# Two VectorE copies written as maxima over an axis of length one, with new fixed instruction orders

**Trace summary.** How to read it: one execution, slowest core, us unless ns; L and a number is a source line. 1 busy time by engine, 2 the same in 40 slices (tenths; PEclk the granted TensorE clock), 3 DMA queues, 4 the chain that set the end, 5 groups by cost and what they waited for, 6 DMA issues and landing times.

```text
span 1054.6 us, 30577 instructions; the slowest of 8 cores (1050.0 to 1054.6 us)
## 1 busy us (share of the span) xinstructions
PE 946.3 (90%) x11104; PEld 717.3 (68%) x11104; DVE 826.0 (78%) x2053; ACT 842.9 (80%) x1936; POOL 487.6 (46%) x463
## 2 busy tenths in 40 slices
PE   5799999999999999999857779999999999999995
PEld 3577777767777777677644557777777777777674
DVE  4988888888988888889624587887877978878782
ACT  3689889898988988989832378888888889888884
POOL 7455545545545545545400244444544544454330
PEclk9999999999999999999988789999989999999896
DMA  8400220230040040022200040040220220400100
GB/s 248 112 11 2 61 63 1 50 74 2 23 102 2 2 112 12 2 64 60 81 1 1 1 117 7 8 116 2 61 63 2 62 62 2 117 7 2 17 7 8
DMA packets 67411, 46.10 MB, mean 44 GB/s; under 512 B 52032, under 2 KB 55872, under 8 KB 67136
## 3 DMA queue, kind: packets, MB, share of 16 engines
q1 hardware_dynamic: 67264, 44.15, 16.3%
HBM read 37.67 MB, written 0.18 MB: 36 GB/s over the span
## 4 chain that ended last, share of the span: by engine, by line
PE 63%; ACT 12%; DVE 12%; issue 11%; POOL 1%; DVEq 0%; DMA 0%; ACTq 0%; POOLq 0%; SPq 0%
PE psum L567 12%; PE psum L607 6%; PE psum L428 6%; PE psum L438 5%; PE psum L594 5%; PE psum L489 4%; PE psum L651 4%; PE psum L492 3%; PE psum L490 3%; ACT squares L868 3%; PE psum L678 2%; ACT band L847 2%; PE psum L523 2%; DVE q_terms L1136 2%; PE psum L525 1%
## 5 line engine op out<-in xcount | busy, mean ns | idle before, releaser
L1375 POOL TENSOR_TENSOR probs<-probs,inv_sum 128x512 f32<-128x512 f32 (+1 forms) x96 | 89.8, 935 | 331.8 <-DVE inv_sum L1095 331.8
L567 PE MATMUL psum<-khat,q_rotated 128*32 128x256 f32 x2608 | 167.0, 386 | 11.5 <-issue 11.5
L1383 POOL TENSOR_TENSOR k_rotated<-k_terms 128x512 f32<-128x512 f32 (+2 forms) x96 | 107.0, 1115 | 75.2 <-DVE k_terms L1136 75.2
L489 PE MATMUL psum<-xs,wqk_split 128*128 128x256 f32 (+2 forms) x384 | 124.5, 324 | 18.3 <-ACT xs L794 9.1
L1390 POOL TENSOR_TENSOR q_rotated<-q_terms 128x512 f32<-128x512 f32 (+2 forms) x96 | 106.9, 1114 | 69.3 <-DVE q_terms L1136 69.0
L567 PEld LDWEIGHTS psum<-khat,q_rotated 128*32 128x32 f32 x2608 | 82.0, 110 | 69.5 <-issue 28.2
L1136 DVE SCALAR_TENSOR_TENSOR k_terms<-psum,vecs,rotary 128x512 f32<-128x512 f32 (+2 forms) x192 | 118.1, 657 | 2.4 <-ACT squares L868 2.2
L1368 POOL TENSOR_TENSOR probs<-probs,inv_q 128x512 f32<-128x512 f32 (+1 forms) x96 | 89.9, 936 | 64.3 <-DVE probs L1125 63.6
L1136 DVE SCALAR_TENSOR_TENSOR q_terms<-psum,vecs,rotary 128x512 f32<-128x512 f32 (+2 forms) x192 | 118.0, 655 | 0.2 <-issue 0.2
L492 PE MATMUL psum<-xs,wqk_split 128*128 128x256 f32 (+2 forms) x384 | 114.1, 297 | 4.0 <-DVE xs L1056 3.9
L832 ACT ACTIVATE band<-probs_t 32x256 f32<-32x256 f32 (+1 forms) x288 | 109.3, 380 | 9.9 <-DVE probs_t L1104 5.7
(11 more groups left out here) (136 smaller groups left out, 2055.5 us busy)
## 6 DMA issues: line engine op xcount, KB each, us to landing
wqk<-w_qk_dram SPq DMA_DIRECT2D x48, 256.0 KB, 5.3
wv<-w_v_dram SPq DMA_DIRECT2D x12, 512.0 KB, 7.1
wo<-w_o_dram SPq DMA_DIRECT2D x12, 512.0 KB, 4.1
khat<-khat SPq DMA_DIRECT2D x48, 128.0 KB, 3.3
w<-w_dram SPq DMA_DIRECT2D x12, 341.0 KB, 4.8
w<-w_dram SPq DMA_DIRECT2D x12, 192.0 KB, 5.4
rotary<-rot_dram SPq DMA_DIRECT2D x2, 1024.0 KB, 12.8
rotary<-rot_dram SPq DMA_DIRECT2D x1, 2048.0 KB, 7.7
```

The lines of the kernel that those rows point to most:

```text
L489: mm(out, high, xs[:, 0, 0:TOK[n]], start=True, stop=False)
L567: last = mm(bank[WIN * q:WIN * (q + 1), j * width:(j + 1) * width], qr[:, ab, WIN * i:WIN * (i + 1)], khat[:, gw, ab, :, WIN * i:WIN * (i ...
```

**Starting point.**

| what | before |
|---|---|
| median of 3 runs | 1056.54 us (1054.44 to 1081.81) |
| profiled execution: time / span of its slowest core | 1056.42 us / 1054.6 us |
| spans of the 8 cores | 1050.0 to 1054.6 us |
| busy: PE / DVE / ACT / POOL | 946.3 / 826.0 / 842.9 / 487.6 us |
| chain that ended last | PE 63%, ACT 12%, DVE 12%, issue 11%, POOL 1% |
| `place_keys` on DVE (L1177) | 192 copies, 43.4 + 15.4 + 17.1 us |
| `place_own` on DVE (L1187) | 96 copies, 20.6 + 5.0 us |

**Task.**

```python
for i in range(6):                                   # DEPTH; DIM 128, 16 heads of 64, window 32
    x = attn_layer(shift_tokens(x), Wqkv[i], q_scale[i], k_scale[i], Wo[i]) + x
    x = ffn_layer(shift_tokens(x), ln_g[i], ln_b[i], W1[i], b1[i], W2[i], b2[i]) + x
...
def attn_layer(x, Wqkv, qs, ksc, Wo):                # per head
    q = l2norm(q) * qs;  k = l2norm(k) * ksc
    q = q * cos * scale + rotate_half(q) * sin * scale
    k = k * cos * inv + rotate_half(k) * sin * inv
    out = local_attention(q, k, v)                   # own window of 32 and the one before it
    return out @ Wo
...
x = x + 0.5 * ffn_stack(layernorm(x))                # the six layers above
x = x + attention(layernorm(x))                      # one full attention, D 128
x = x + 0.5 * ffn_stack(layernorm(x))                # the six layers again
```

**Change tried.** The two copies of VectorE are written as a maximum over an added last axis of length one, so the values are the same. The `body` orders of all engines are replaced; most of them are the old cycle with its start at another place (so `emit` runs over one more step at each end) and with some neighbours exchanged.

```diff
-            for n in range(steps.start - 2, steps.stop + 3):
+            for n in range(steps.start - 3, steps.stop + 4):
                 body(n, GROUPS * n, unit, step)
...
             def place_keys(w):
...
-                    last = v.tensor_copy(khat[rows, gw, :, h, WIN:WIN + TOK[m]], k_normed[rows, :, 0:TOK[m]])
+                    last = v.reduce_max(khat[rows, gw, :, h, WIN:WIN + TOK[m]], k_normed[rows, :, 0:TOK[m]].unsqueeze(3), AX_X)
                 last.then_inc(keys_set_too, 1)
             def place_own(w):
...
-                    last = v.tensor_copy(band[rows, 0:nj, :, WIN * q:WIN * (q + 1)], probs_t[rows, 0:nj, :, 1, :])
+                    last = v.reduce_max(band[rows, 0:nj, :, WIN * q:WIN * (q + 1)], probs_t[rows, 0:nj, :, 1, :].unsqueeze(4), AX_X)
                 last.then_inc(placed_too, 1)
```

The end of a step's work in TensorE's order, before (the first line ends one step's body, the rest begins the next) and after:

```diff
-                unit(project_heads, u - 1)
-                unit(scores, u + 1)
-                unit(queries, u + 3)
-                step(centre, n - 1)
-                unit(spread_keys, u + 2)
-                step(variance, n - 1)
-                unit(keys, u + 3)
-                unit(heads, u)
-                unit(lengths, u + 3)
...
-                unit(mask_scores, u - 2)
-                step(spread_rstd, n - 2)
-                unit(scores, u - 2)
-                step(gates, n - 2)
-                step(ups, n - 2)
-                step(down, n - 2)
+                unit(scores, u - 3)
+                unit(project_heads, u - 5)
+                unit(queries, u - 1)
+                step(centre, n - 2)
+                unit(spread_keys, u - 2)
+                unit(mask_scores, u - 2)
+                step(variance, n - 2)
+                unit(keys, u - 1)
+                unit(heads, u - 4)
+                step(spread_rstd, n - 2)
+                unit(lengths, u - 1)
+                unit(scores, u - 2)
+                step(gates, n - 2)
+                step(ups, n - 2)
+                unit(mask_scores, u - 1)
+                step(down, n - 2)
```

More of the change, by code:

```diff
@@ L399, in body @@
             def body(n, u, unit, step):
[L401 to L408, removed]
+                unit(keep_past_keys, u - 8)
+                unit(load_parts, u - 9)
+                unit(load_parts, u - 11)
+                unit(keep_past_keys, u - 3)
+                unit(keep_past_keys, u - 2)
+                unit(load_parts, u - 6)
+                unit(keep_past_keys, u - 5)
+                step(next_rotary, n - 3)
             emit(body, 0)
@@ L682, in body @@
             def body(n, u, unit, step):
+                unit(mask_scores, u - 3)
+                unit(lengths, u - 2)
+                unit(heads, u - 5)
+                unit(scores, u - 3)
[3 more added lines that the diff above has]
+                unit(spread_keys, u - 2)
                 unit(mask_scores, u - 2)
+                step(variance, n - 2)
+                unit(keys, u - 1)
+                unit(heads, u - 4)
                 step(spread_rstd, n - 2)
+                unit(lengths, u - 1)
                 unit(scores, u - 2)
@@ L688, in body @@
                 step(ups, n - 2)
+                unit(mask_scores, u - 1)
                 step(down, n - 2)
-                unit(mask_scores, u - 1)
+                unit(project_heads, u - 4)
                 unit(spread_keys, u - 1)
@@ L694, in body @@
                 unit(some_values, u, 0)
+                unit(mask_scores, u)
+                unit(lengths, u)
                 unit(heads, u - 3)
-                unit(lengths, u)
-                unit(keys, u + 1)
                 unit(scores, u - 1)
                 unit(some_values, u, 1)
+                unit(keys, u + 1)
+                unit(queries, u + 1)
                 unit(spread_keys, u)
-                unit(queries, u + 1)
                 unit(some_values, u + 1, 0)
-                unit(mask_scores, u + 1)
+                unit(keys, u + 2)
+                unit(lengths, u + 1)
                 unit(heads, u - 2)
-                unit(lengths, u + 1)
-                unit(project_heads, u - 4)
-                unit(mask_scores, u)
+                unit(scores, u)
                 unit(project_heads, u - 3)
-                unit(scores, u)
                 unit(queries, u + 2)
                 unit(spread_keys, u + 1)
-                unit(keys, u + 2)
-                unit(heads, u - 1)
+                unit(some_values, u + 1, 1)
                 unit(project_heads, u - 2)
-                unit(lengths, u + 2)
-                unit(some_values, u + 1, 1)
-                unit(project_heads, u - 1)
-                unit(scores, u + 1)
-                unit(queries, u + 3)
-                step(centre, n - 1)
-                unit(spread_keys, u + 2)
-                step(variance, n - 1)
-                unit(keys, u + 3)
-                unit(heads, u)
-                unit(lengths, u + 3)
             layer_norm(0)
@@ L938, in body @@
             def body(n, u, unit, step):
[L940 to L963, removed]
                 step(keep_centred, n - 1)
                 step(square_centred, n - 1)
-                unit(split_weights, u + 3)
                 step(guess_deviations, n - 1)
-                unit(some_values, u + 1, 1)
+                unit(exponentials, u + 1)
                 unit(square_keys, u + 3)
                 unit(square_queries, u + 3)
-                unit(exponentials, u + 1)
+                unit(place_keys, u + 2)
                 unit(save_values, u)
-                unit(place_keys, u + 2)
+                unit(split_weights, u + 3)
+                step(affine, n - 1)
                 unit(guess_lengths, u + 3)
-                step(affine, n - 1)
                 step(gates, n - 1)
@@ L978, in body @@
                 step(next_input, n + 1)
+                unit(exponentials, u + 2)
                 unit(place_past, u + 1)
-                unit(exponentials, u + 2)
                 unit(square_keys, u + 4)
                 unit(square_queries, u + 4)
+                unit(place_keys, u + 3)
                 unit(some_values, u + 4, 0)
-                unit(place_keys, u + 3)
+                unit(split_weights, u + 4)
                 unit(save_values, u + 1)
+                unit(guess_lengths, u + 4)
+                unit(place_own, u + 2)
+                unit(some_values, u + 4, 1)
+                unit(square_keys, u + 5)
+                unit(place_past, u + 2)
+                unit(square_queries, u + 5)
+                unit(exponentials, u + 3)
+                unit(place_keys, u + 4)
+                unit(some_values, u + 5, 0)
+                unit(guess_lengths, u + 5)
+                unit(square_keys, u + 6)
+                unit(save_values, u + 2)
+                unit(split_weights, u + 5)
+                unit(place_own, u + 3)
+                unit(square_queries, u + 6)
+                unit(place_past, u + 3)
+                unit(exponentials, u + 4)
+                unit(place_keys, u + 5)
+                unit(some_values, u + 5, 1)
+                unit(save_values, u + 3)
+                unit(guess_lengths, u + 6)
+                unit(place_own, u + 4)
+                unit(place_past, u + 4)
+                unit(split_weights, u + 6)
             layer_norm(0)
@@ L1258, in body @@
             def body(n, u, unit, step):
+                unit(query_products, u - 3)
+                unit(transpose_probs, u - 5)
+                unit(root_lengths, u - 3)
+                unit(maxima, u - 4)
+                unit(place_own, u - 5)
+                unit(subtract_max, u - 4)
+                unit(normalise_keys, u - 3)
+                unit(queries_by_token, u - 3)
+                unit(place_keys, u - 3)
+                unit(sum_rows, u - 4)
+                unit(clamp_lengths, u - 2)
@@ new lines, in body @@
+                unit(query_products, u - 2)
+                unit(transpose_probs, u - 4)
+                unit(key_products, u - 2)
+                step(residual, n - 2)
+                unit(root_lengths, u - 2)
+                unit(maxima, u - 3)
+                unit(place_own, u - 4)
+                unit(subtract_max, u - 3)
+                unit(normalise_keys, u - 2)
+                unit(place_keys, u - 2)
+                step(root_variances, n - 2)
+                unit(sum_rows, u - 3)
@@ new lines, in body @@
+                unit(query_products, u - 1)
+                step(scale_by_rstd, n - 2)
+                unit(clamp_lengths, u - 1)
+                unit(transpose_probs, u - 3)
+                unit(key_products, u - 1)
+                unit(maxima, u - 2)
+                unit(queries_by_token, u - 2)
+                unit(subtract_max, u - 2)
+                step(hide, n - 2)
+                unit(root_lengths, u - 1)
+                step(finish, n - 2)
+                unit(place_own, u - 3)
@@ L1260, in body @@
+                unit(queries_by_token, u - 1)
+                step(next_low_input, n)
```

(34 more changed lines are left out.)

**Forecast.** The prediction took TensorE to bound the steps, with waits mostly through it. From 1056.5 us it added 12 us for slower VectorE copies and took back 6 us for the new orders: about 1062 us, range 1040 to 1085.

**After the run.** New time over old: 0.9636, so faster.

The changed kernel takes 1017.56 us (median; 1015.98 in its quickest run), against 1056.54 us at first and 1057.06 and 1056.37 us in the runs beside the experiments. The ratio is 0.9636 with a 95% interval of 0.9602 to 0.9669: faster by 3.6%. (Medians are of all runs; the ratios leave out runs in which the cores of one die ran slower at a lower clock, and where every run but one was such, the time of that one is given.)

What follows compares the result with a forecast made beforehand.

Steps and rivals of the forecast that it cites:

- What a maximum takes: VectorE's key copies and own blocks: a maximum runs at the reductions' pace, 683 and 417 ns against copies' 417 and 287 ns.
- some 50 us: VectorE per core: estimated added time of all maxima, including 27.7 us for widest key copies and 9.4 us for wider own blocks.
- A quarter of 50 us, 12 us: Share of VectorE's added time put on the path, since its fixed order moves back what follows a copy; most should vanish.
- The observation that ScalarE's half of the key tile ends later: Key tile: VectorE's keys end at 251.5, ScalarE's half at 254.6, so matmuls wait for ScalarE and most added time vanishes.
- 1056.5 + 12 - 6: Whole kernel: starting time plus 12 us of VectorE's added time less 6 us for the new orders, about 1062 us.
- the gain of the orders, 6 us: All engines' new orders: exchanges of neighbours fill some of TensorE's idle time, taking 6 us back.
- 3 us in 60: TensorE's idle time in a 60 us stretch of either stack, busy for about 57 us.
- The way to the other side: Whole kernel: order search removes 1 us of TensorE idle in some 15 stretches, slower copies wholly hidden; about 1041 us.

**Why the prediction was wrong.**

**The main cause.** The 39 us are the gain of the new orders, and with GpSimd at work it came only with the maxima. With the maxima in both kernels the orders are worth 61.0 us (1078.55 to 1017.56), with copies in both 2.1 us (1057.06 to 1054.99). The new orders let VectorE's copies fall on GpSimd's instructions, where they wait, and a maximum does not wait. In the new orders a wide copy of an own block that met GpSimd took 0.863 us on average, one that did not 0.271 us, a maximum 0.400 us either way; of the widest key copies 95 of 104 met GpSimd, at 0.924 us against 0.417 us. With GpSimd's work cut to 8 columns, copies in the same orders took 1006.72 us and maxima 1011.37 us. So the gain is neither the maxima's by themselves (in the old orders they cost 21.5 us) nor the orders' by themselves: the maxima remove a conflict that the old orders mostly keep clear of, and the new orders use the freedom.

The Trainium skill has this conflict in "SBUF — State Buffer", section "Who interferes with whom": copies on VectorE can enter modes that take the ports it shares with GpSimd, whichever comes first keeps them for its whole instruction and the other waits, and a reduction on trn2 never takes them. The traces agree: all 36 wide copies of own blocks that began inside a GpSimd instruction ended 0.14 or 0.15 us after it, and the maxima took 0.40 us whether they met one or not.

**What a maximum takes: right.** The prediction put it at the pace of the kernel's reductions, 683 ns for 512 elements and 417 ns for 256. It was 661 and 397 ns; the maxima took 45.3 us more than the copies had, all forms together, where some 50 us were forecast.

**How much of that reaches the end: mis-sized where it applies.** A quarter of 50 us, 12 us, was put on the path. In the old orders with maxima it was 21.5 us, where the two instructions' time on VectorE had grown by 46 us. In the new orders, with GpSimd's work cut, maxima in place of copies cost 4.7 us, where VectorE's busy time had grown by 43 us (812.0 to 855.1). The observation that ScalarE's half of the key tile ends later, so that TensorE's matmuls wait for ScalarE, was no guard, and the trace doesn't show that wait: in the kernel before none of TensorE's idle time before those matmuls ends with ScalarE's half, and in the old orders with maxima 3.4 us do. What grew more was TensorE's wait for the products that VectorE's fixed order lists behind the maxima, from 1.4 to 8.2 us.

**The step that failed: the sum, "1056.5 + 12 - 6".** It adds a cost of the maxima and a gain of the orders as if each could be had alone, and it charges the maxima against 417 and 287 ns, the copies' time in the old orders. That time belongs to the place as much as to the copy: in the old orders most copies lay in GpSimd's pauses or grazed them (one pair of key copies sits in a pause of 4.82 us, and 26 of the 104 widest key copies met GpSimd). In the new orders the same copies took 880 and 584 ns, and against those the maxima save VectorE 48.5 us (906.7 to 858.2) instead of costing it 50. The two parts together are worth 59 us more than their separate effects add up to (1076.5 by addition, 1017.6 measured).

**The term that was mis-sized most: the gain of the orders, 6 us.** With the maxima in both kernels it measured 61.0 us. The idle time of TensorE that it was taken from, 3 us in 60, was read about rightly: over 300 us of the first stack it was 18.0 us, 6%. The change halved it to 8.9 us, at a full clock in that stretch. The way to the other side that the prediction named (a third of the idle time filled, slower copies wholly hidden, 1041 us) had the direction and the filling of idle time, but not its size, and neither the conflict with GpSimd nor the clock.

**The clock: not in the sum at all.** In the second stack of the kernel before, the granted clock fell to the lower of its two levels for a few microseconds at nearly every step. Windows of 1 us behind a step's end, before (length, then busy time and count of TensorE's matmuls, its weight loads, VectorE, ScalarE and GpSimd; granted clock, DMA share, GB/s):

```profile
697.00:698.00 1.00, 0.79 (x8) 0.67 (x7) 0.00 (x0) 0.95 (x4) 0.00 (x0) 1.00 0.00 0
698.00:699.00 1.00, 0.49 (x3) 0.38 (x3) 0.68 (x3) 0.96 (x3) 0.00 (x0) 1.00 0.45 29
699.00:700.00 1.00, 1.00 (x10) 1.00 (x10) 1.00 (x4) 0.95 (x4) 0.00 (x0) 1.00 0.54 66
700.00:701.00 1.00, 1.00 (x6) 0.64 (x4) 0.95 (x3) 0.95 (x3) 0.00 (x0) 0.69 0.92 328
701.00:702.00 1.00, 1.00 (x7) 0.61 (x8) 0.97 (x4) 0.56 (x1) 0.43 (x1) 0.50 1.00 395
```

TensorE was busy for 0.79 and 0.49 of the first two of these microseconds, then wholly, and the clock fell to 0.50 (1.2 of 2.4 GHz). After the change the windows of 10 us from 660 to 960 us held 1.00 but for those from 820 to 840 us (a mean clock of 0.98 instead of 0.95). The 3% over that stack's 450 us or so make 14 us of the 39, an estimate. The clock is not the cause by itself. In the first stack it was 1.00 before and after, over 180 to 480 us, and ten steps there still became 15.2 us shorter. In the second stack the new orders with copies had the same 0.98, and saved 11 us of the 22 us that the changed kernel saves there; how much of these 11 us is the clock's was not separated. Over the whole kernel they came out at 1054.99 us, with VectorE in 46% of the chain that ended last.

**Left open.** Which of the exchanges fills TensorE's idle time can't be said. Of its waits, those for ScalarE's squares fell from 10.1 to 2.8 us and those of the key and query projections for one part of ScalarE's input tile from 9.1 to 1.6 us, while those for VectorE's layer norm rows rose from 9.3 to 17.1 us. With TensorE's order alone put back the kernel took 1255.7 us, with VectorE's alone 1177.0 us, both worse than the old and the new set. How the 37.4 us divide between keys and own blocks was not tried, and neither was a cure that keeps the copies.

**What to carry to other kernels.**

A duration read from a trace holds for the place in which the instruction stands: before pricing its replacement, sort its occurrences by what other engines do beside them, and look at the smallest and the largest, not at the mean alone. Where a VectorE instruction would fall on GpSimd's, a slower VectorE instruction that doesn't wait for GpSimd (here 661 ns) can beat a faster one that does (417 ns alone, 924 ns where the two meet). When a change brings a new form of an instruction and new orders together, ask what the orders could not do before; testing each part alone says little of the pair.

**What the runs showed that was not expected.**

- A wait for the other engine shows as a longer copy, not as a gap: VectorE read as 906.7 us busy, 48.5 us above the kernel with the nominally slower maxima, with hardly any idle time before the copies (1.4 us before the 104 widest key copies).
- GpSimd pays too, but less: its subtractions for the query and key weights took 1352 ns on average beside copies, 1283 ns beside maxima.
- One engine's old order among the other engines' new ones cost 120 and 199 us against the kernel before, more than any change of an instruction here.
